# Attention steps in other places: the context product ahead of the query transposes, in a fused sampling, attention and expert kernel

## The chip, the cores and the metric

One core of a Trainium2 chip. The metric is the device time of one execution in microseconds. All data are float32. Below, PE is TensorE (PEld its weight loads), DVE is VectorE, ACT is ScalarE, POOL is GpSimd (it issues the gathers) and SP is SyncE (it issues the other DMAs).

## The reference

The input is 32 images of 64 channels, 128x128 pixels. Three layers follow, cut to what matters here:

```python
# 1: deformable sampling, 1024 query points an image, 8 sample points a query
q_feat = bilinear_sample(fm, ref); queries = q_feat @ W_q.T
off = (gelu(layer_norm(q_feat @ W_o1 + b_o1)) @ W_o2 + b_o2) * 4
sampled = bilinear_sample(fm, ref + off * scale)          # data-dependent gather
attn = softmax(q . k / sqrt(dh)); h = sum(attn * v)       # over the 8 points
# 2: linear attention over the 1024 tokens, 4 heads of 32
q, k, v = split(rmsnorm(layernorm(h)) @ w_qkv)            # k, v with 4 memory tokens
q = softmax(q, over d) * SCALE;  k = softmax(k, over n)
context = einsum('bhdn,bhen->bhde', k, v)
out = einsum('bhde,bhdn->bhen', context, q)
h = h + rmsnorm(out @ w_out + b_out) + x
# 3: mixture of experts, top 2 of 16, all 16 computed and gated
h = h + layernorm(x + sum(topk_w * expert(x)))
```

The context does not need the softmax of q; only the product of context and q does.

## The kernel before, in words

The 32 images are worked in 16 pairs; the two images lie side by side in the partitions. `body(i)` has 16 steps g, 8 tiles of 128 queries for each image of pair i. In each step every engine runs a list written out by hand: the samples of tile g of pair i (weighted corners `wbuf` on DVE, `sample_T` and `sample_kv` on PE, copies on ACT, `scores` on DVE), the experts of tile g of pair i-1 (`gate_inputs`, `inputs_T`, `up`, `relu`, `down`, `output`), and pieces of three generators that are resumed with `next` at fixed spots:

- `side`: in steps 0 to 7 `chunk(i+1, g)`, which transposes an image chunk of the next pair (`xa<-img`, L391) into `rows` and interpolates the query features (L413); from step 8 `queries(i+1)`, the projections (L427), GELU and offsets that end in `idx` and in the corner weights. POOL gathers the next pair's samples once `idx` is there.
- `attn`: `attention(i-1, 1)`, the second image of the pair before, from step 1; `attention(i, 0)` from step 9. Both end by the seventh step.
- `fin`: the last layer norm of an image's output, from steps 0 and 8.

Below, steps 0 to 7 of a body are its first half and 8 to 15 its second. SP loads image chunks (L302), stores corner maps (L325) as soon as ACT has copied a chunk's last rows (a wait at L308) and stores outputs (L331); a load stands behind the store ahead of it.

**Places.** The attention has six resumptions in each step on each engine, so place p is spot p mod 6 of the step p//6 after its first: places 12 to 17 are step 3 or 11, 18 to 23 step 4 or 12, 24 to 29 step 5 or 13. The six spots on PE are: after `sample_T`, after the first `up`, after `output`, after `sample_kv`, after the second `up`, at the end. On ACT: after the `sampT` and `yT` copies, after the first `relu`, after the `moe` copy, after the `kv_sb` copy, after the second `relu`, at the end. On DVE: with `gate_inputs`, with the next tile's samples, alone, with the average over values (`attend`, every fourth step), with `scores`, and with `scores`, `side` and `fin`. Engines run in order: a wait in a piece holds all that stands behind it. `side` is resumed five times in steps 0 to 7 and twice in steps 8 to 15 on PE and ACT, and twice a step on DVE.

The attention's pieces pass through one PSUM tile `cb`; each use is filled once (`cb_filled`) and emptied once (`cb_emptied`) in a fixed order, f0+1 to f0+14. On PE: transposes of `xn` (place 4), keys (6), queries (7), the maxima `d33` (9), keys and values (10, 12), query transposes `qs` (14), context `ek`, `va` (15, L539 and L540), its transpose `cmT` (18), `wout` (19), `ms` with `qnT` (20, L554), `x2` transposes (30), gates (31) and their transpose (37). DVE: centre (0), norms (1, 2), key maximum (7), query maximum (9, L1207), query sum and scaling (12, L1212), context scaling (16, L1218), residual (19), squares' sum (22, L1227), second norm, `h1` and `cen` (24), third sum (26, L1239), `x2` (28), top 2 (32, L1251), gates (34). ACT: square (1), seed (2, L741 to L744), copies `xnT` (4), `ek` (6), `qs` (7), `emem` (9), `ek` and `va` (10, 12), exponential of `qs` between them (11), `qnT` (14), `cm` (18), `ms` (19), square and `cen` from the output (20), seed (23), square of `cen` (25), seed (27), `x2end` (29), `xnT` (30), `lg` (31), exponential (34), `gT` (37). Line 391 is the helper `transpose`, 715 `copy`, 718 `square`, 1051 `tt`.

## Time and profile before

| | before |
|---|---|
| median of 3 runs | 3686.06 us (3676.38 to 3691.97) |
| the profiled execution | 3682.74 us, span 3680.9 us |
| PE, PEld, DVE busy | 3183.1, 2752.9, 2797.9 us |
| ACT, POOL busy | 2127.1, 2253.4 us |
| granted TensorE clock | 0.952 of 2.4 GHz in the mean |

"Granted clock" 1.00 is 2.4 GHz and 0.50 is 1.2 GHz; a value between is a stretch with both. "Idle before" in brackets is the time an engine stood still ahead of an instruction, with what released it. The chain that ended last is followed back from the last instruction. Times of a timeline are from the span's start. Steps are bounded by the starts of `sample_T` (L458) on PE.

### The profile page before, as it was taken

What the parts mean: (1) busy time and instruction counts of PE and PEld (TensorE: products, weight loads), DVE (VectorE), ACT (ScalarE), POOL (GpSimd) and SP (SyncE); (2) the same over time, 40 slices, a digit from 0 to 9 for tenths busy, and PEclk for the clock granted to TensorE, in tenths of its full rate; (3) what the DMA queues carried; (4) which work ended last, traced back from release to release, by engine and by line L of the source; (5) the groups of instructions that cost most, each with busy time, mean ns of one, the idle gap of its engine ahead of it and who ended that gap; (6) DMA issues with size and microseconds to landing.
All of it is one profiled execution on the core that took longest, in us unless ns stands there. A gap on an engine that the chain in (4) does not pass through costs nothing.

```text
span 3680.9 us, 90047 instructions
## 1 busy us (share of the span) xinstructions
PE 3183.1 (86%) x36896; PEld 2752.9 (75%) x36896; DVE 2797.9 (76%) x4768; ACT 2127.1 (58%) x4401; POOL 2253.4 (61%) x2052
## 2 busy tenths in 40 slices
PE   2475989989898988989899898989899898998887
PEld 1355878778787877878787787878778787877776
DVE  1148788887878878787887878788787878878863
ACT  1233656656565665657566665756566575655554
POOL 0177777666665757666675766667576666757700
PEclk9977999999999999999999999999999999999999
DMA  4694956748394764839376583938567393843300
GB/s 147 213 328 128 288 165 216 232 143 275 100 306 128 227 214 151 269 103 309 121 232 207 166 261 116 305 114 255 178 186 241 123 302 110 262 149 97 89 4 7
DMA packets 681990, 686.98 MB, mean 187 GB/s; under 512 B 76156, under 2 KB 599408, under 8 KB 665072
## 3 DMA queue, kind: packets, MB, share of 16 engines
q1 hardware_dynamic: 583280, 412.66, 36.6%
q0 software_dynamic: 98304, 268.57, 22.7%
q8 instruction: 296, 4.85, 0.5%
q14 instruction: 110, 0.90, 0.1%
HBM read 406.34 MB, written 274.73 MB: 185 GB/s over the span
## 4 chain that ended last, share of the span: by engine, by line
PE 50%; DVE 24%; ACT 11%; DMA 5%; issue 4%; SPq 3%; POOL 3%; DVEq 0%; POOLq 0%; ACTq 0%
PE hb L603 10%; PE yb L618 9%; PE st L458 6%; ACT hid L919 5%; DVE kv_sb L1051 5%; DMA img<-x_dram 5%; PE xa L391 5%; PE hb L476 4%; DVE wbuf L1051 4%; PE cb L391 3%; POOL gath L368 3%; PE xt L391 2%; PE xa L413 2%; DVE xg L1051 2%; PE cb L539 2%
## 5 line engine op out<-in xcount | busy, mean ns | idle before, releaser
L368 POOL DMA_INDIRECT gath<-corner_map,idx x2048 | 2253.2, 1100 | 1235.8 <-issue 614.9
L1051 DVE TENSOR_TENSOR wbuf<-gath,w 128x1024 f32<-128x1024 f32 x512 | 617.1, 1221 | 162.2 <-PE st L458 97.0
L919 ACT ACTIVATE hid<-hb 128x1024 f32<-128x1024 f32 x512 | 524.9, 1025 | 323.5 <-PE hb L603 313.8
L603 PE MATMUL hb<-xgT,w 64*128 64x128 f32 x8192 | 619.1, 293 | 101.6 <-ACT kv_sb L715 101.6
L603 PEld LDWEIGHTS hb<-xgT,w 64*128 64x128 f32 x8192 | 533.2, 196 | 199.7 <-issue 198.2
L618 PE MATMUL yb<-hid,w 128*64 128x128 f32 x8192 | 578.5, 283 | 92.9 <-ACT hid L919 44.8
L618 PEld LDWEIGHTS yb<-hid,w 128*64 128x64 f32 x8192 | 453.5, 139 | 179.5 <-ACT hid L919 102.3
L458 PE MATMUL st<-id_sb,wbuf 128*128 128x128 f32 x3328 | 433.2, 282 | 21.5 <-DVE wbuf L1051 21.5
L391 PE MATMUL xa<-id_sb,img 128*128 128x128 f32 x2048 | 351.2, 298 | 112.5 <-DVE outb L1401 58.6
L715 ACT ACTIVATE rows<-xa 128x512 f32<-128x512 f32 x512 | 306.7, 599 | 209.6 <-PE xa L391 208.2
L458 PEld LDWEIGHTS st<-id_sb,wbuf 128*128 128x128 f32 x3328 | 371.3, 144 | 51.9 <-issue 26.3
L391 PEld LDWEIGHTS xa<-id_sb,img 128*128 128x128 f32 x2048 | 246.0, 153 | 170.4 <-issue 84.3
L1051 DVE TENSOR_TENSOR xg<-gates,x 128x512 f32<-128x512 f32 x512 | 340.2, 687 | 33.4 <-PE xt L391 31.2
L715 ACT ACTIVATE sampT<-st 128x512 f32<-128x512 f32 x256 | 152.3, 595 | 362.3 <-PE st L458 362.3
L391 PE MATMUL xt<-id_sb,xg 128*128 128x128 f32 x2048 | 328.0, 285 | 2.0 <-DVE xg L1051 2.0
L476 PE MATMUL hb<-wkv,sampT 64*128 64x128 f32 x4096 | 319.0, 299 | 9.7 <-ACT sampT L715 6.4
L476 PEld LDWEIGHTS hb<-wkv,sampT 64*128 64x128 f32 x4096 | 268.8, 200 | 57.1 <-issue 50.1
L715 ACT ACTIVATE xgT<-xt 128x512 f32<-128x512 f32 x512 | 307.2, 600 | 6.0 <-PE xt L391 6.0
L715 ACT ACTIVATE kv_sb<-hb 128x1024 f32<-128x1024 f32 x256 | 261.6, 1022 | 81.3 <-PE hb L476 80.9
L391 PEld LDWEIGHTS xt<-id_sb,xg 128*128 128x128 f32 x2048 | 249.8, 149 | 18.4 <-issue 6.1
L1051 DVE TENSOR_TENSOR kv_sb<-kv_sb,q_sb 128x512 f32<-128x512 f32 x256 | 176.8, 691 | 18.6 <-ACT kv_sb L715 18.1
L1146 DVE TENSOR_REDUCE sc<-kv_sb 128x64 f32<-128x512 f32 x256 | 175.3, 685 | 4.5
(192 smaller groups left out, 4131.6 us busy)
## 6 DMA issues: line engine op xcount, KB each, us to landing
corner_map<-rows SPq DMA_DIRECT2D x224, 1024.0 KB
img<-x_dram SPq DMA_DIRECT2D x128, 1024.0 KB
gath<-corner_map,idx POOLq DMA_INDIRECT x2048
corner_map<-rows SPq DMA_DIRECT2D x32, 960.0 KB
out_dram<-outb SPq DMA_DIRECT2D x32, 256.0 KB, 3.6
interp_sb<-interp_dram SPq DMA_DIRECT2D x1, 1024.0 KB
w<-w_dram SPq DMA_DIRECT2D x1, 512.0 KB
w<-w_dram SPq DMA_DIRECT2D x2, 252.0 KB
```

Source lines behind the costliest of these rows:

```text
L368: pool.indirect_dma_start(gath[s][:, p, :], None, corner_maps[par].rearrange("y x c -> (y x) c"), bass.IndirectOffsetOnAxis(idx[par][:, g, ...
L391: return nc.tensor.transpose(dst, src, id_sb[:, :])
L413: last = mm(xa[j * C:(j + 1) * C, q * QR:(q + 1) * QR], rows[k % 2][:, j, 1 + y0 + r, :], interp_sb[:, (2 * qy + r) * QR:(2 * qy + r + 1) ...
L458: last = mm(st[:, (2 * h + q) * 128:(2 * h + q + 1) * 128], wbuf[h][:, k, 2 * q:2 * q + 2, :].rearrange("p s c -> p (s c)"), id_sb[:, :], ...
L476: last = mm(hb[:, b * 512 + q * 128:b * 512 + (q + 1) * 128], sampT[g % 2][half, q * 128:(q + 1) * 128], wkv[half, :], start=True, stop=True)
L539: mm(cb[:, 0:HID + 1], ek[:, t, :], va[:, t, :], start=(t == 0), stop=False)
L603: last = mm(hb[:, a * 512 + n * F:a * 512 + (n + 1) * F], w1[half, 4 * h + n, :], xgT[half, 4 * h + n, :], start=True, stop=True)
L618: last = mm(yb[a * C:(a + 1) * C, 0:128], w2[:, e * C:(e + 1) * C], hid[:, a, n, :], start=(h == 0 and n == 0), stop=(h == 1 and n == 3))
L715: return nc.scalar.activation(dst, src, ACT.Copy)
L919: nc.scalar.activation(hid[:, :, :, :].rearrange("p a n f -> p (a n f)"), hb[:, :], ACT.Relu).then_inc(h_relu, 1)
L1051: return V.tensor_tensor(out_, a, b, op)
L1146: V.reduce_sum(sc[:, g % 4, :, :].rearrange("p s h -> p (s h)"), kv_sb[:, 0, :].rearrange("p (n d) -> p n d", d=DH), AX).then_inc(scored, 1)
```

## The change

Only the order of the three programs changes. The idle places between pieces are rewritten as `idle(n)` with other numbers. The places that move, before and after:

| engine | piece | before | after |
|---|---|---|---|
| PE | context product | 15 | 15 |
| PE | query transposes `qs` | 14 | 19 |
| PE | `cmT`, `wout`, `ms` | 18, 19, 20 | 20, 21, 22 |
| PE | gates, gates transposed | 31, 37 | 32, 38 |
| ACT | first square | 1 | 0 |
| ACT | `xnT` | 4 | 5 |
| ACT | `qnT` | 14 | 19 |
| ACT | `cm`, `ms`, square and `cen` | 18, 19, 20 | 20, 21, 23 |
| ACT | second seed, square of `cen` | 23, 25 | 24, 27 |
| ACT | third seed, `x2end` | 27, 29 | 28, 28 |
| ACT | `lg`, `gT` | 31, 37 | 32, 38 |
| DVE | second norm piece | 2 | 1 |
| DVE | query maximum | 9 | 7 |
| DVE | query sum and scaling | 12 | 14 |
| DVE | residual | 19 | 21 |
| DVE | third sum, `x2` | 26, 28 | 25, 26 |
| DVE | top 2 | 32 | 33 |

The context product now waits for use f0+6 to be emptied and the query transposes for f0+7; it was the other way round. `side` is resumed five times in every step on PE and ACT, and `queries` is spread to suit: PE's three projections go from the 1st, 2nd and 3rd resumption of two a step to the 3rd and 5th of step 8 and the 2nd of step 9; ACT's copies of them from the two of step 8 and the first of step 9 to the 4th of step 8 and the 1st and 2nd of step 9; `hT` goes one later in step 11; the rest stays where it was. On DVE the corner weights follow `idx` without an end of step between them, and the last two additions of `finish` come one resumption later.

The core of the diff, PE first:

```diff
+                yield from idle(2)
                 for t0, nt in QO:
 
                     pe.wait_ge(xa_emptied, n * XA_USES + u)
...
                     last.then_inc(xa_filled, 1)
+                    yield from idle((2, 2, 10)[u - XA_USES + 5])
                     u += 1
-                    yield
-                yield
-                yield
-                yield
...
                     last.then_inc(cb_filled, 1)
-                    yield from idle(2)
+                    yield from idle((2, 3)[u])
+
+                pe.wait_ge(cb_emptied, f0 + 6)
+                for t in range(TILES):
+                    mm(cb[:, 0:HID + 1], ek[:, t, :], va[:, t, :], start=(t == 0), stop=False)
+                mm(cb[:, 0:HID + 1], emem[:, :], mvT[:, :], start=False, stop=True).then_inc(cb_filled, 1)
+                yield from idle(4)
 
                 pe.wait_ge(qn_ready, i * 2 + j + 1)
-                pe.wait_ge(cb_emptied, f0 + 6)
...
                 last.then_inc(cb_filled, 1)
-                yield
-
-                pe.wait_ge(cb_emptied, f0 + 7)
-                for t in range(TILES):
-                    mm(cb[:, 0:HID + 1], ek[:, t, :], va[:, t, :], start=(t == 0), stop=False)
-                mm(cb[:, 0:HID + 1], emem[:, :], mvT[:, :], start=False, stop=True).then_inc(cb_filled, 1)
-                yield from idle(3)
+                yield from idle(1)
 
                 pe.wait_ge(cb_emptied, f0 + 8)
                 transpose(cb[:, 0:128], cmT[:, :]).then_inc(cb_filled, 1)
-                yield
...
                     last = mm(cb[:, t * 2 * C:(t + 1) * 2 * C], qnT[:, t * 128:(t + 1) * 128], ms[:, :], start=True, stop=True)
                 last.then_inc(cb_filled, 1)
-                yield from idle(10)
+                yield from idle(8)
...
                 last.then_inc(cb_filled, 1)
-                yield
+                yield from idle(2)
...
                         sample_T(i, g)
-                    if g < TILES:
-                        next(side, None)
+                    next(side, None)
                     next(attn, None)
                     if not first:
...
+                yield from idle(3)
                 if past(n, S2, -S2):
                     act.wait_ge(k_used, n * S2 - S2)
...
+                    yield from idle((2, 1, 2)[u - XA_USES + 5])
                     u += 1
-                    yield
...
-                yield
 
                 act.wait_ge(cen_ready, n2 + 1)
                 square(sq[:, :, :], cen[:, :, :]).then_inc(sq_done, 1)
-                yield
+                yield from idle(2)
 
...
-                    yield
+                    yield from idle((1, 1)[u])
                     if u == 0:
                         act.wait_ge(qmax_done, i * 2 + j + 1)
                         nc.scalar.activation(qs[:, :, :], qs[:, :, :], ACT.Exp).then_inc(eq_done, 1)
-                    yield
-
-                act.wait_ge(cb_filled, f0 + 7)
+                    yield from idle((1, 6)[u])
+
+                act.wait_ge(cb_filled, f0 + 8)
                 copy(qnT[:, :], cb[:, :]).then_inc(cb_emptied, 1)
-                yield from idle(4)
+                yield from idle(1)
...
                 square(sq[:, :, :], two[:, :, 0, :])
                 copy(cen[:, :, :], two[:, :, 1, :]).then_inc(cb_emptied, 1)
-                yield from idle(3)
+                yield from idle(1)
 
                 act.wait_ge(dev_ready, n3 + 2)
...
-                yield from idle(2)
+                yield from idle(3)
 
                 act.wait_ge(cen_ready, n2 + 2)
...
-                yield from idle(2)
+                yield from idle(1)
...
                 rsqrt_seed(st8[:, 8, :], st8[:, 9, :], st8[:, 10, :], st8[:, 11, :], LN_SCALE,
                            eps_sb[:, 1:2]).then_inc(seed_ready, 1)
-                yield from idle(2)
 
                 act.wait_ge(x2_ready, i * 2 + j + 1)
                 link(copy(x2end[j][:, :], x2[j][:, :, C - 1]))
...
-                yield END
...
-                yield END
 
                 dve.wait_ge(seed_ready, n3 + 1)
...
-                yield from idle(5)
+                yield from idle(6)
...
-                yield from idle(2)
 
                 dve.wait_ge(cb_emptied, f0 + 3)
                 yield from link(V.reduce_max(qst[:, 0, :], qs[:, :, :], AX))
                 tt(qs[:, :, :], qs[:, :, :], bc(qst[:, 0, :], HD), ALU.subtract).then_inc(qmax_done, 1)
-                yield from idle(3)
+                yield from idle(7)
...
-                yield from idle(4)
-
-                dve.wait_ge(cb_filled, f0 + 8)
+                yield from idle(2)
+
+                dve.wait_ge(cb_filled, f0 + 7)
                 yield from link(V.reciprocal(rs[:, 0:1], cb[:, HID:HID + 1]))
...
-                yield from idle(3)
+                yield from idle(5)
 
                 tt(xln[:, :, :], xln[:, :, :], hj, ALU.add)
-                yield from idle(3)
+                yield from idle(1)
 
                 dve.wait_ge(cb_emptied, f0 + 11)
...
-                yield from idle(2)
+                yield from idle(1)
 
...
-                yield from idle(2)
+                yield from idle(1)
-                yield from idle(4)
+                yield from idle(7)
...
-                yield END
+                yield from idle(2)
...
```

## Rows read from the trace of the kernel before

**Rows 1.** The page's chain that ended last, shares of the span by engine.
```profile
PE 50%; DVE 24%; ACT 11%; DMA 5%; issue 4%; SPq 3%; POOL 3%; DVEq 0%; POOLq 0%; ACTq 0%
```

**Rows 2.** Busy time by stretch: steps 4, 5, 11, 13, then a whole pair (9 to 8).
```profile
core 0: us, PE busy (x) PEld busy (x) DVE busy (x) ACT busy (x) POOL busy (x), PEclk, DMA share, GB/s
1700.55:1714.32 13.77, 13.30 (x173) 11.91 (x170) 11.77 (x17) 9.87 (x23) 11.03 (x10) 1.00 0.99 311
1714.32:1726.18 11.86, 11.76 (x160) 10.44 (x157) 9.42 (x16) 8.81 (x21) 5.41 (x6) 1.00 1.05 307
1576.65:1597.10 20.45, 16.17 (x150) 14.02 (x149) 13.81 (x21) 8.85 (x15) 4.27 (x4) 0.83 0.34 130
...
1609.65:1623.16 13.51, 9.12 (x110) 7.69 (x108) 12.36 (x23) 6.64 (x17) 10.50 (x10) 1.00 0.35 98
...
1549.93:1761.89 211.96, 192.20 (x2308) 167.77 (x2306) 173.76 (x295) 132.10 (x275) 139.61 (x128) 0.97 0.64 201
```

**Rows 3.** Table of waits: engine, line waited for, total us, times, longest.
```profile
DVE rs L1218 <- PE cb L540: 117.1, 32, 5.7
...
PE cb L391 <- DVE qs L1051: 66.9, 18, 13.8
...
ACT st L741 <- DVE st L1228: 53.9, 15, 5.9
```

**Rows 4.** Timeline of step 11, PE and DVE: start, us, instruction, idle before.
```profile
1585.83 1.97 PE L391 MATMUL cb<-id_sb,qs 128*128 128x128 f32 x8 [3.42 <-DVE qs L1051]
...
1590.37 2.05 PE L539 MATMUL cb<-va,ek 128*128 128x129 f32 x16
...
1592.87 0.17 DVE L1218 RECIPROCAL rs<-cb 128x1 f32<-128x1 f32 x1 [4.82 <-PE cb L540]
```

**Rows 5.** Busy time by stretch, behind the gaps of steps 11 and 13.
```profile
1585.80:1590.40 4.60, 4.57 (x29) 4.12 (x29) 2.25 (x2) 1.51 (x2) 0.00 (x0) 0.54 0.01 4
...
1618.00:1622.00 4.00, 2.84 (x36) 2.30 (x36) 3.05 (x6) 3.21 (x10) 3.25 (x3) 1.00 0.35 97
```

**Rows 6.** Timeline of step 13, ACT and PE.
```profile
1614.00 0.43 PE L629 MATMUL yb<-b2bd,gT 128*128 128x64 f32 x2 [1.29 <-ACT yT L715]
...
1617.43 0.63 ACT L718 ACTIVATE qs<-cen 128x512 f32<-128x512 f32 x1 [2.57 <-DVE cen L1063]
1618.32 1.09 PE L618 MATMUL yb<-hid,w 128*64 128x128 f32 x16 [2.12 <-ACT moe L715]
```

**Rows 7.** Chain in order of time: input transposes and key/value product, slow and fast.
```profile
1587.80 0.85 PE xt L391 x4
1588.66 1.78 PE hb L476 x16
...
1648.21 1.09 PE hb L476 x16
```

**Rows 8.** Timeline of step 3: query transposes at full clock and ACT's copy.
```profile
1689.78 1.04 PE L391 MATMUL cb<-id_sb,qs 128*128 128x128 f32 x8
...
1690.85 1.02 ACT L715 ACTIVATE qnT<-cb 128x1024 f32<-128x1024 f32 x1 [0.17 <-PE cb L391]
```

**Rows 9.** Timeline of steps 4 to 7, ACT, DVE, PE and SP.
```profile
1707.51 0.59 ACT L715 ACTIVATE cen<-cb 128x512 f32<-128x512 f32 x1
1710.34 0.68 DVE L1227 TENSOR_REDUCE st<-qs 128x8 f32<-128x512 f32 x1
...
1720.91 1.25 SPq L302 DMA_DIRECT2D img<-x_dram  x1
1724.80 5.00 SPq L325 DMA_DIRECT2D corner_map<-rows  x2
1725.12 1.12 PE L413 MATMUL xa<-interp_sb,rows 128*64 128x32 f32 x32
1729.54 0.66 PE L391 MATMUL xa<-id_sb,img 128*128 128x128 f32 x4 [1.40 <-DMA img<-x_dram]
1729.92 4.14 SPq L302 DMA_DIRECT2D img<-x_dram  x1
...
1741.82 0.60 PE L391 MATMUL xa<-id_sb,img 128*128 128x128 f32 x4
```

103 lines of the change are left out of this document (47 added, 56 removed).

## Prediction

> **What bounds the kernel now.** I read the page first, then the steps of one pair in the middle of the run, then the table of waits, then the timelines of the steps in which the waits lie. The chain that ended last is half TensorE, a quarter VectorE, 11% ScalarE [rows 1]: no engine is the bound alone. One pair takes 211.96 us, in which TensorE is busy 192.20 and VectorE 173.76 [rows 2]; TensorE works through its list and is held where the list reaches a product of VectorE or ScalarE too soon. Two steps stand out: 11 with 20.45 us for 16.17 of TensorE work, and 13 with 13.51 for 9.12. Steps 4 and 5 hold hardly any idle time (13.30 of 13.77, 11.76 of 11.86) [rows 2]. So the room is in the second half of a pair (steps 8 to 15), and the first half (0 to 7) has little to give.
>
> The waits say what step 11 is. VectorE waits 117.1 us, 32 times, for the context product, once in each attention, and TensorE 66.9 us, 18 times, for the normalised queries `qs` [rows 3]. In step 11 TensorE stands 3.42 us at place 14, the query transposes, until `qs` is done; 8 transposes follow, and the context product starts only at 1590.37. VectorE, done with its samples, waits 4.82 us at place 16 for it, with the scores and the next pair's offsets queued behind [rows 4]. VectorE is idle 20.45-13.81 = 6.6 us in this step [rows 2], most of it here. Behind the 3.42 us gap the granted clock was 0.54 for 4.6 us, that is mostly the 1.2 GHz level, while behind a gap of 2.12 us in step 13 it stayed at 1.00 [rows 5, 6]: the first wait costs more than its length.
>
> Step 13 is a second kind: ScalarE, which works in order, stands still. Its second seed, at place 23, waits for VectorE's `st` 53.9 us in 15 times, 3.6 each [rows 3], and its square at place 25 waits 2.57 us for `cen`; the small copies `yT` and `moe` are queued behind, and TensorE waits 1.29 and 2.12 us for them [rows 6].
>
> **The change part by part.** No instruction is added or taken away, so durations stand; only the order on TensorE, ScalarE and VectorE moves. POOL's and SP's programs stay.
>
> Step 11. The context product no longer stands behind the queries: what it needs is copied at place 12. From 1582.41 (1585.83-3.42) TensorE goes straight on. Saved there: the 3.42 us gap, the 1.97 us of transposes, which move to step 12 [rows 4], and the slow clock on the next two groups, 1.78-1.09 = 0.7 us on the key/value product [rows 7] and about half of 0.85, 0.4 us, on the transposes before it: 6.5 us. VectorE makes `qs` at place 14 instead of 12, behind the samples, some 2.4 us later than the 1585.8 of now; the context, at 1582.4+0.5+1.1+2.05+0.3 = 1586.4, is there before it, and the 4.82 us go.
>
> Step 12. The transposes now stand at place 19, where they take 1.04 us at full clock, and the next product at place 20 waits for ScalarE's copy of them, 1.02 us [rows 8], which itself is behind a ReLU: 0.4 us of stall. Cost 1.4 us, so the gain is 5.1. The interpolation weights of the next pair's samples move on VectorE from step 12 into step 11; no cover is needed, since the same work precedes the same average of values.
>
> Step 13. The seed goes from place 23 to 24, behind the `yT` copy, and the square from 25 to 27, behind `moe` and the key/value copy: TensorE's 1.29 and 2.12 us go. What is late next is VectorE, which asks for the square at place 25 when ScalarE reaches it at 27. By the timeline ScalarE has copied the keys just when `cen` is ready, so here that wait is under 1 us, and the scores and the next inputs queued behind it still come in time. I take 3 us of the 3.4. Steps 11 to 13 then come to 8 us less. In 14 pairs: 14 x 8 = 112 us.
>
> Steps 8 to 10, edits with one answer. The query projections move two places later within their steps; ScalarE's first square moves ahead of a ReLU of steps 1 and 9, in which TensorE waits for a key/value copy anyhow; on VectorE two passes over the query scores come ahead of the GELU, whose exponential ScalarE then awaits longer, with the last input copy of step 10 behind it, which is used a step later. Nothing; without that cover 1 us a pair either way, 15 in all. The finish's last two adds go one place later, so the output's store and, behind it on SP, two loads for the next pair's first chunks are issued part of a step later in step 10; they are used five steps on.
>
> Steps 3 to 5: here the change costs. Step 3 loses the transposes (0.9 us; no wait stands there), step 4 takes them with a 0.5 us stall. Worse, ScalarE's copy of the projected output goes from place 20, done at 1708.1, to 23, the end of the step, near 1714; VectorE asks for it at place 22 and in this half is there at 1710.34 [rows 9]. It waits near 4 us, with the scores queued behind, and all that follows slips by some 5 us. At place 28 ScalarE then takes the last seed and at once waits for `x2`, with the row copy of the image chunk queued behind. That copy comes some 3.4 us later, and TensorE's interpolation, now at 1725.12, and SP's store, now at 1724.80, wait for it; the next load is queued behind that store [rows 9]. TensorE loses 2.7 us in step 5. Against 0.9-1.5-2.7 = -3.3 us stand 0.4 us in step 1 (the earlier square) and the wait for an image in step 6, 1.40 us in this pair [rows 9], of which I let 0.6 absorb the slip: net cost 2.3 us; 15 pairs: 35 us.
>
> Whether the new gap in step 5 also halves the clock is open. It would be near 2.2 us long; a gap of 2.12 us left the clock at 1.00, one of 3.42 did not [rows 4, 5, 6]. It is nearest to the first, so I take nothing; at the other end it is 1 to 2 us a pair, up to 30 us in all. The Trainium skill (TensorE: Matmul & The Clock Gate, Part 1) has the throttled state as the default, and activity as what releases it. By that rule the change may lose in step 5 in the coin in which it gains in step 11, and the sum would be 47 us in place of 77; the gaps of 2.12 and 3.42 us agree with it, both with activity around them.
>
> Sum: 112-35 = 77 us. The profiled execution took 3682.74 us (span 3680.9), so 3606; the median of the runs shown, 3686.06, lies 3.3 above it, and I say 3610. That is 2.1% under the median. A measurement of this kernel can tell about 0.5%, 18 us, from no change.
>
> **The rivals.** *A larger gain (3558 to 3575).* If the slip of step 5 is taken up by the image wait and by VectorE's slack in the first half, the 112 us remain: 3682.7-112 = 3571. For it: the DMA engines' busy share is 0.99 and 1.05 in steps 4 and 5 [rows 2], so that half may be paced by them. Against: the row copy feeds that very queue. Chance 0.17.
>
> *Nothing (3668 to 3704).* VectorE's busy time does not fall, and each new wait at places 22, 25 and 26 is VectorE waiting for a ScalarE that comes later. If the gap of step 11 only moves on to steps 12 and 13, the second half gains 3 us: 14 x 3 - 35 = 7 us. Here belongs too that the context product still waits for something where it now stands, so that the change does not do what it says. For it: the 3.6 us of ScalarE behind VectorE [rows 3] show how tightly they follow each other. Against: at full load VectorE arrives last in steps 12 and 13. Chance 0.15.
>
> *Slower (3705 to 3770).* One mechanism: in step 5 ScalarE, in order, stands before `x2` and holds the row copy, hence SP's store and the load behind it. If that load lands late in the saturated half, TensorE waits for the image in steps 6 and 7, some 4 us each, on top of the 2.7 us and of 2 us for the clock: 12.7 us a pair, 15 x 12.7 - 112 = 78 us slower, 3761. It decides from 112/15 = 7.5 us a pair. Against: the load of 1720.91 was awaited until 1729.54, 8.6 us; the one of 1729.92 at that rate lands 3.3 us ahead of its use at 1741.82 [rows 9], and that use slips as well. Chance 0.12.
>
> **How the numbers follow.** My forecast, 3575 to 3645, has 0.52; 0.04 lies between it and no change. Then 0.17, 0.15 and 0.12. The time is that of the likeliest case. The range 3560 to 3690 takes in most of the larger gain, the 30 us of the clock and the 15 of steps 8 to 10, and most of no change; it leaves out the slower case and little else. Faster by over 0.5%: 0.52+0.17+0.04 = 0.73; same 0.15; slower 0.12.
>
> **What would show it.** Right: VectorE's wait for the context product falls from 117.1 us to under 20 and TensorE's for `qs` to near nothing; step 11 takes about 14 us at a clock near 1.0, step 13 about 11; in the first half VectorE newly waits 3 to 5 us at the reduction of place 22 (line 1227 now), and TensorE about 2 us before the interpolation of step 5. Wrong: a step 11 as long as now, or steps 12 and 13 longer by what it loses. Steps 4 and 5, 25.6 us now, longer by 8 us or more would be the slower case, and not longer at all the larger gain.

## The result, and the profile after

| | before | after |
|---|---|---|
| median | 3681.22 us (3675.76 to 3691.97, 4 runs) | 3514.32 us (3512.73 to 3516.06, 4 runs) |
| ratio | | 0.954, interval 0.9514 to 0.9566 |
| span of the profiled execution | 3680.9 us | 3513.4 us |
| granted TensorE clock, mean | 0.952 | 0.982 |

The change takes 167 us, 4.6%, off the time. I had said 76 us (3610 against 3686) and 3560 to 3690: the sign was right, the size less than half of the true one, and the result lies 46 us under my range.

The page of the kernel after: its head, the busy times, and the chain that ended last.

```profile
span 3513.4 us, 90046 instructions
...
PE 3111.8 (89%) x36896; PEld 2676.5 (76%) x36896; DVE 2794.4 (80%) x4768; ACT 2124.3 (60%) x4401; POOL 2354.5 (67%) x2052
...
PE 50%; DVE 21%; ACT 15%; issue 5%; POOL 5%; DMA 3%; SPq 2%; ACTq 0%; POOLq 0%; DVEq 0%
```

TensorE does the same 36896 products in 3111.8 us instead of 3183.1. The products are the same ones in other places, and the mean granted clock is higher (0.982 against 0.952), so I read these 71 us of TensorE's time as clock; how much of it lies on the path that ends last, the page does not say. VectorE's work did not change; on the chain ScalarE has taken a part of its share [rows 1].

The table of waits of the kernel after: engine, line waited for, us in total, times, longest.

```profile
DVE st L1212 <- ACT cen L710: 84.7, 17, 11.1
...
PE hb L601 <- ACT kv_sb L710: 59.2, 94, 2.6
...
PE xa L413 <- ACT rows L710: 35.8, 30, 1.8
...
DVE rs L1203 <- PE cb L530: 19.6, 16, 2.5
...
PE xa L391 <- DMA img<-x_dram: 16.1, 13, 2.9
```

The wait that I aimed at, VectorE's for the context product, fell from 117.1 to 19.6 us [rows 3], and TensorE's for `qs` from 66.9 us in 18 times [rows 3] to 6.3 in one. The first row is new: VectorE now waits for `cen` at place 22. Whether it costs anything is for the experiments. The second row is one I had passed over. Two rows of the kernel before answer to it and to the last one:

```profile
PE hb L603 <- ACT kv_sb L715: 101.6, 118, 4.0
...
PE xa L391 <- DMA img<-x_dram: 24.8, 26, 2.7
```

The second `up` product of a step stands behind ScalarE's copy `kv_sb`. It waited 101.6 us in all, and now 59.2.

Busy time by stretch, steps 1, 5, 9, 11, 12 and 13 of one pair of the kernel after. Columns: start and end; length, busy us and count of PE, PEld, DVE, ACT and POOL; granted clock; DMA share; GB/s.

```profile
1587.75:1601.86 14.11, 12.27 (x163) 10.94 (x161) 12.25 (x24) 10.29 (x25) 11.06 (x11) 1.00 0.96 309
...
1644.97:1659.09 14.12, 12.07 (x160) 10.43 (x157) 11.96 (x22) 9.60 (x25) 8.18 (x8) 1.00 1.03 320
...
1694.39:1706.65 12.26, 10.02 (x118) 8.66 (x116) 11.10 (x23) 7.70 (x19) 9.52 (x10) 1.00 0.34 97
...
1719.05:1733.18 14.13, 13.32 (x143) 11.33 (x141) 13.74 (x22) 8.37 (x15) 5.61 (x6) 1.00 0.68 234
1733.18:1746.36 13.18, 12.46 (x139) 11.00 (x138) 12.84 (x24) 7.23 (x13) 8.57 (x7) 1.00 0.18 55
1746.36:1756.53 10.17, 9.05 (x111) 7.70 (x109) 9.83 (x18) 6.95 (x18) 8.04 (x8) 1.00 0.34 97
```

The same view of the kernel before, steps 1 and 9 (steps 11 and 13 are in [rows 2]):

```profile
1655.10:1671.30 16.20, 13.75 (x163) 12.36 (x161) 12.56 (x25) 10.43 (x25) 12.55 (x13) 0.89 0.90 289
...
1761.89:1777.48 15.59, 12.61 (x118) 10.94 (x117) 13.29 (x27) 8.77 (x22) 11.93 (x13) 0.79 0.33 96
```

**Where the time came from.** Mean length of each step over pairs 2 to 14 (13 pairs; pair 0, which has no pair before it, pair 1 and pair 15 are apart), us:

| step | 1 | 3 | 4 | 5 | 6, 7 | 8 | 9 | 11 | 12 | 13 | 14 |
|---|---|---|---|---|---|---|---|---|---|---|---|
| before | 16.20 | 15.12 | 13.77 | 11.86 | 25.50 | 9.95 | 14.86 | 20.86 | 12.55 | 14.01 | 11.02 |
| after | 14.11 | 14.25 | 14.73 | 14.17 | 24.80 | 10.76 | 12.27 | 14.13 | 13.18 | 10.17 | 11.27 |
| change | -2.1 | -0.9 | +1.0 | +2.3 | -0.7 | +0.8 | -2.6 | -6.7 | +0.6 | -3.8 | +0.2 |

Steps 0, 2, 10 and 15 differ by 0.1 at most. That is -12.0 us a pair (-0.4 in the first half, -11.6 in the second), 155.5 us in 13 pairs. Pair 0 gives 10.6 us more and the end from pair 15 on 4.2; pair 1 and the start take 2.8 back. Sum 167.5, the difference of the spans.

Step 11 did what I said, 6.7 us against 6.5. The sum is wrong because steps 1 and 9 give 4.7 us a pair, of which I had counted 0.4. The experiments ask why.

My theory after this reading: the order gives what step 11 shows, and a second, separate gain comes from TensorE's clock behind the gap before the second `up` of steps 1 and 9, which the earlier first square cuts. The rivals: the order gives the whole gain and steps 1 and 9 only follow it; or the gain there is the spread of the queries or the seeds; or it is the square's shorter way to `kv_sb` and not the clock.

### The profile page after: what moved, and what is told of

Its sections match the earlier page's. It is cut to its first block, busy times and chain, and to the rows that moved or that the text cites. A ratio compares the mean times of both kernels' runs of the same rounds, so it can differ in the third digit from the quotient of the medians.

```text
span 3513.4 us, 90046 instructions
## 1 busy us (share of the span) xinstructions
PE 3111.8 (89%) x36896; PEld 2676.5 (76%) x36896; DVE 2794.4 (80%) x4768; ACT 2124.3 (60%) x4401; POOL 2354.5 (67%) x2052
## 4 chain that ended last, share of the span: by engine, by line
PE 50%; DVE 21%; ACT 15%; issue 5%; POOL 5%; DMA 3%; SPq 2%; ACTq 0%; POOLq 0%; DVEq 0%
PE hb L601 10%; PE yb L616 9%; PE st L460 7%; ACT hid L913 6%; PE hb L478 5%; POOL gath L368 5%; DVE kv_sb L1041 4%; PE xa L391 4%; DVE wbuf L1041 4%; PE xt L391 3%; PE xa L413 3%; DMA img<-x_dram 2%; ACT kv_sb L710 2%; PE cb L552 2%; PE cb L529 2%
## 5 line engine op out<-in xcount | busy, mean ns | idle before, releaser
L368 POOL DMA_INDIRECT gath<-corner_map,idx x2048 | 2354.3, 1150 | 974.6 <-issue 625.1
L601 PE MATMUL hb<-xgT,w 64*128 64x128 f32 x8192 | 591.4, 284 | 59.2 <-ACT kv_sb L710 59.2
L601 PEld LDWEIGHTS hb<-xgT,w 64*128 64x128 f32 x8192 | 507.6, 188 | 155.6 <-issue 153.9
L616 PE MATMUL yb<-hid,w 128*64 128x128 f32 x8192 | 569.5, 280 | 57.4 <-ACT hid L913 43.4
L616 PEld LDWEIGHTS yb<-hid,w 128*64 128x64 f32 x8192 | 445.5, 137 | 141.1 <-ACT hid L913 101.4
L478 PE MATMUL hb<-wkv,sampT 64*128 64x128 f32 x4096 | 307.3, 290 | 34.9 <-ACT hid L913 32.2
L391 PE MATMUL xt<-id_sb,xg 128*128 128x128 f32 x2048 | 318.1, 278 | 6.6 <-DVE xg L1041 6.4
L478 PEld LDWEIGHTS hb<-wkv,sampT 64*128 64x128 f32 x4096 | 260.0, 193 | 82.8 <-issue 80.8
L391 PEld LDWEIGHTS xt<-id_sb,xg 128*128 128x128 f32 x2048 | 234.6, 143 | 27.6 <-DVE xg L1041 11.5
L413 PE MATMUL xa<-interp_sb,rows 128*64 128x32 f32 x4096 | 154.5, 230 | 35.8 <-ACT rows L710 35.8
```

The lines of the kernel that those rows point to most:

```text
L368: pool.indirect_dma_start(gath[s][:, p, :], None, corner_maps[par].rearrange("y x c -> (y x) c"), bass.IndirectOffsetOnAxis(idx[par][:, g, ...
L391: return nc.tensor.transpose(dst, src, id_sb[:, :])
L413: last = mm(xa[j * C:(j + 1) * C, q * QR:(q + 1) * QR], rows[k % 2][:, j, 1 + y0 + r, :], interp_sb[:, (2 * qy + r) * QR:(2 * qy + r + 1) ...
L478: last = mm(hb[:, b * 512 + q * 128:b * 512 + (q + 1) * 128], sampT[g % 2][half, q * 128:(q + 1) * 128], wkv[half, :], start=True, stop=True)
L601: last = mm(hb[:, a * 512 + n * F:a * 512 + (n + 1) * F], w1[half, 4 * h + n, :], xgT[half, 4 * h + n, :], start=True, stop=True)
L616: last = mm(yb[a * C:(a + 1) * C, 0:128], w2[:, e * C:(e + 1) * C], hid[:, a, n, :], start=(h == 0 and n == 0), stop=(h == 1 and n == 3))
```

## The experiments

Twelve kernels, in three batches. Each batch has its own runs of the kernel before, medians 3685.49, 3677.36 and 3678.81 us, and the ratios are to those.

| kernel | what it is | median | ratio and interval |
|---|---|---|---|
| e1 (e1_order) | before + the new order of context product and query transposes | 3584.62 | 0.9724, 0.9702 to 0.9745 |
| e2 (e2_fill) | before + useless products in two gaps | 3621.44 | 0.9815, 0.9792 to 0.9837 |
| e3 (e3_square) | before + the first square one place earlier | 3615.83 | 0.9806, 0.9781 to 0.9832 |
| u (u_order) | after - the new order | 3605.20 | 0.9782, 0.9758 to 0.9807 |
| e4 (e4_spread) | before + the spread query projections | 3670.72 | 0.9983, 0.9966 to 0.9999 |
| e5 (e5_seeds) | before + ScalarE's seeds and square moved | 3681.16 | 1.0012, 1.0 to 1.0024 |
| e6 (e6_order_square) | e1 + e3 | 3534.59 | 0.9612, 0.9596 to 0.9628 |
| e7 (e7_seeds_full) | e5 + VectorE's pieces and `x2end` to suit | 3633.86 | 0.9871, 0.9851 to 0.989 |
| s1 (a_square1) | after, first square back at place 1 | 3535.37 | 0.9607, 0.9591 to 0.9623 |
| x29 (a_x2_29) | after, `x2end` back at place 29 | 3503.21 | 0.9527, 0.9511 to 0.9543 |
| both (a_both) | x29, and ScalarE's `cen` copy one place earlier | 3504.73 | 0.9531, 0.9515 to 0.9547 |
| perj (a_perj) | after, the late pieces at other places for each image | 3514.60 | 0.9552, 0.9536 to 0.9568 |

The key to them is this table, from each kernel's profiled execution: the mean length of four steps over pairs 2 to 14, and in brackets in how many of the 13 pairs the granted clock of that step was below 0.95.

| | step 1 | step 9 | step 11 | step 13 |
|---|---|---|---|---|
| before | 16.20 (13) | 14.86 (13) | 20.86 (13) | 14.01 (6) |
| e1 | 15.80 (8) | 14.21 (10) | 14.28 (0) | 13.36 (7) |
| e2 | 14.56 (0) | 13.01 (0) | 20.05 (13) | 13.79 (4) |
| e3 | 14.11 (0) | 13.18 (1) | 20.47 (13) | 13.68 (2) |
| e4 | 16.19 (13) | 13.31 (7) | 20.65 (13) | 13.72 (3) |
| e5 | 15.64 (8) | 14.61 (12) | 20.69 (13) | 10.38 (0) |
| e6 | 14.11 (0) | 13.08 (0) | 14.21 (0) | 13.25 (6) |
| e7 | 16.40 (13) | 13.76 (6) | 20.74 (13) | 10.40 (0) |
| s1 | 15.64 (8) | 13.23 (7) | 13.85 (0) | 10.17 (0) |
| u | 14.11 (0) | 12.27 (0) | 20.24 (13) | 10.25 (0) |
| after | 14.11 (0) | 12.27 (0) | 14.13 (0) | 10.17 (0) |

**The order alone (e1), and all but the order (u).** The core of e1's edit; ScalarE's and VectorE's counts follow it, and ScalarE's `qnT` copy goes to place 19:

```diff
+                pe.wait_ge(cb_emptied, f0 + 6)
+                for t in range(TILES):
+                    mm(cb[:, 0:HID + 1], ek[:, t, :], va[:, t, :], start=(t == 0), stop=False)
+                mm(cb[:, 0:HID + 1], emem[:, :], mvT[:, :], start=False, stop=True).then_inc(cb_filled, 1)
+                yield from idle(4)
 
                 pe.wait_ge(qn_ready, i * 2 + j + 1)
-                pe.wait_ge(cb_emptied, f0 + 6)
+                pe.wait_ge(cb_emptied, f0 + 7)
...
-                pe.wait_ge(cb_emptied, f0 + 7)
-                for t in range(TILES):
-                    mm(cb[:, 0:HID + 1], ek[:, t, :], va[:, t, :], start=(t == 0), stop=False)
```

> The kernel before with the core of the change alone: the context product at place 15 with the query transposes at 19 behind it, and what must follow them (qnT 19, cm 20, ms 21, output copy 22 on ACT); all other pieces stay where they were. Theory A (the order is one part among several; step 13's waits and the clock of steps 1 and 9 belong to other parts): step 11 falls by 6 to 7 us, steps 12 to 14 change by less than 2 us together, steps 1 and 9 do not change, steps 3 to 5 get 1 to 2 us longer: 4 to 6 us a pair, 60 to 90 us in all, about 3600. Rival (the order carries nearly the whole gain, the rest is ornament): 140 us or more, 3540 or less. VectorE's wait for the context product falls from 117.1 us to under 20 by both.

> The kernel after with the core undone: query transposes at 14 and context product at 15 again, qnT, cm, ms and the output copy at 14, 18, 19, 20, the query scaling on VectorE at 12; all other moved pieces stay moved (squares, seeds, x2, queries, finish, query maximum at 7). If the parts add up: gain over before is 167 us less what the order alone gives, so some 80 us, about 3600. Theory A in steps: step 11 back near 20 us, step 13 short as after (10 to 11 us), steps 1 and 9 short as after (14.1 and 12.3 us), and steps 3 to 5 no longer than before because the output copy is at place 20 again. Rival (the parts need each other: without the order the other moves only shift waits): within 20 us of before.

Measured: e1 gains 2.8%, 101 us; taking the order out of the whole change costs 2.4% (0.9782 against 0.954), 89 us. Step 11 is 6.6 us shorter with e1 and 6.1 longer with u. That is 13 x 6.6 = 86 of the 101 us (of 112 in the profiled execution, the fastest of its four); most of the rest is clock in steps 1, 9 and 13 (table). In u, step 6 has the low clock in 10 of 13 pairs, in the kernel before in none, and takes 1.1 us more than after: some 15 of its 89 us. One part of my expectation for u failed. I had said that steps 3 to 5 would be no longer than before, as the output copy is back at place 20, but step 5 takes 14.17 us as in the kernel after (see the price in step 5 below). So step 11 is worth what I priced, but the order is not the whole gain.

**The first square (e3, s1) and useless products (e2).** In steps 1 and 9 of the kernel before, ScalarE runs the attention's first square at place 1, behind the first ReLU. e3 moves that one instruction of 0.63 us to place 0, ahead of the ReLU, and nothing else:

```diff
-                yield
                 act.wait_ge(cen_ready, n2 + 1)
                 square(sq[:, :, :], cen[:, :, :]).then_inc(sq_done, 1)
-                yield
+                yield from idle(2)
```

e2 leaves the order as it is and puts 8 needless products of TensorE ahead of the second `up` of steps 1 and 9 (the profile counts 16, two for each float32 product). It does more work than the kernel before, and its sums go into an unused part of `yb`:

```diff
+                if h == 1 and sampled and g % TILES == 1:
+                    for n in range(FILL):
+                        mm(yb[:, 256:384], id_sb[:, :], id_sb[:, :], start=False, stop=False, skip_group_check=True)
```

> The kernel before with ScalarE's first square of the attention at place 0 instead of 1, nothing else. Theory: VectorE no longer waits 0.4 us for it in step 1, the variance is 0.5 us earlier, the gap of TensorE ahead of the second up of step 1 falls from 2.45 us to under 2, and with that the clock of step 1 stays at 1.00: step 1 gets about 2 us shorter, 15 times: 25 to 30 us. Step 9 does not change, since its square waits for VectorE anyway. Rival (the gain of step 1 comes from VectorE's second norm piece that moved from place 2 to 1): under 8 us.

> The kernel before with 8 products of the identity with itself, which nobody reads, put on TensorE ahead of the wait for the key/value copy in steps 1 and 9, some 1.7 us of extra work inside the idle time of 2.5 to 3 us that stands there. Clock theory (the gap as such costs nothing that could be had back, but it halves the granted clock, and that costs 1.2 to 2 us in what follows): the granted clock of steps 1 and 9 rises from about 0.88 to 1.00, steps 1 and 9 with 10 get 1.2 to 2 us shorter although TensorE does more, 29 of them: 35 to 55 us less, about 3640. Rival (the steps after got shorter because VectorE and ScalarE deliver earlier, and the clock only records it): no change within 5 us, or a little slower, 3686 to 3695.

> The kernel after with ScalarE's first square back at place 1. Theory: the gap of step 1 is again over 2.4 us and the clock falls there to about 0.89, as before the change: step 1 about 16 us, 1.5 to 2 us a pair; step 9 gets 0.5 to 1.5 us longer, since its idle time stands in one piece again, though the later query projections shorten it by 0.8: 30 to 50 us more than after, 3545 to 3565. Rival (in the whole change the square no longer matters, since the other moves close the gaps): less than 10 us.

Measured: e3 gains 70 us, 1.9%, and e2, with more work, 64 us. Both are more than I had expected (25 to 30, and 35 to 55), and I had said that e3 would leave step 9 as it is; it takes 1.7 us off it. In s1 the square goes back to place 1 in the changed kernel, and 21 us are lost (25 by the ratios), less than the 30 to 50 of my theory and more than the 10 of the rival; steps 1 and 9 are low again in 8 and 7 pairs. The timeline of TensorE in step 9 of the kernel before, and the granted clock of the 3 us that begin there (the third number from the end):

```profile
1559.71 2.08 PE L603 MATMUL hb<-xgT,w 64*128 64x128 f32 x16 [2.98 <-ACT kv_sb L715]
```

```profile
1559.71:1562.71 3.00, 3.00 (x21) 2.78 (x22) 2.90 (x7) 1.26 (x2) 1.79 (x2) 0.50 0.19 61
```

The same step of e3:

```profile
1529.78 1.16 PE L476 MATMUL hb<-wkv,sampT 64*128 64x128 f32 x16 [1.23 <-ACT hid L918]
1530.87 1.09 PE L618 MATMUL yb<-hid,w 128*64 128x128 f32 x16
1533.63 1.16 PE L603 MATMUL hb<-xgT,w 64*128 64x128 f32 x16 [1.66 <-ACT kv_sb L715]
```

```profile
1533.63:1536.60 2.97, 2.88 (x36) 2.52 (x38) 2.87 (x7) 2.15 (x4) 1.76 (x2) 1.00 0.28 83
```

TensorE idles as long in the two, 1.23+1.66 = 2.89 against 2.98 us. But in e3 the square stands ahead of the ReLU, the products before the gap come 1.23 us later, and the idle time is in two pieces. The second `up` starts 9.8 us after the start of the step in both kernels, so here the square's place shortens no way to `kv_sb`. The clock stays at 1.00, and `up` takes 1.16 us, not 2.08. And e2, with the gap filled:

```profile
1751.62 2.05 PE L601 MATMUL yb<-id_sb 128*128 128x128 f32 x16
1754.58 1.16 PE L607 MATMUL hb<-xgT,w 64*128 64x128 f32 x16 [0.91 <-ACT kv_sb L719]
```

The filling takes 2.05 us of time that was idle anyway. It shows that the clock alone is enough: the order, and what waits for what, are those of the kernel before, and only the idle stretch is cut. Of the 4.7 us that steps 1 and 9 give in the change, that leaves 1.2 to all the rivals together. Steps 1 and 9 together fall by 3.5 us a pair, 45 us in 13 pairs. Beyond those, step 11 is 0.8 us shorter: in 10 of its 13 pairs its clock is 0.91 and not 0.83. In e3 step 1 gains 0.5 us more than in e2, the part that is no clock: there the second `up` starts 9.6 us after the start of the step instead of 10.1, and the gap ahead of it shortens, as in the kernel after, from 2.45 to 1.55 us.

**The queries' spread (e4).** Only the projections of `queries` and their copies move:

```diff
                     last.then_inc(xa_filled, 1)
+                    yield from idle((2, 2, 10)[u - XA_USES + 5])
                     u += 1
-                    yield
...
-                    if g < TILES:
-                        next(side, None)
+                    next(side, None)
```

> The kernel before with the queries' pieces alone spread as in the change (five resumptions in every step on PE and ACT; the projections two places later, hT one later). Theory (the gain of steps 8 and 9 comes from the first square, as its run alone showed): steps 8 and 9 change by less than 1 us together, all within 10 us of before. Rival (the projections' later place fills the idle time of step 9 and keeps the clock): step 9 and 10 some 1.5 us shorter, 20 us or more in all.

Measured: 0.9983, 7 us, hardly to be told from nothing. My theory, under 1 us in steps 8 and 9 together, holds as a sum (0.7 less) and not step by step. Step 9 is 1.6 us shorter, half of it by clock (low in 7 pairs of 13 instead of all), but step 8 is 0.8 longer, as in the kernel after, and step 1 as before. So the spread has its place in the -2.6 of step 9: e3 reaches 13.18 there, and the kernel after, with both, 12.27; it gives back nearly as much in step 8.

**The seeds (e5, e7).** e5 moves ScalarE's seeds and the square of `cen` as the change does, and leaves VectorE and `x2end` where they were. e7 moves those too. The four waits that change in e5, ahead of the second seed, the square, the third seed and `x2end`:

```diff
-                yield from idle(3)
+                yield from idle(4)
...
-                yield from idle(2)
+                yield from idle(3)
...
-                yield from idle(2)
+                yield from idle(1)
...
-                yield from idle(2)
+                yield from idle(1)
```

In e7 the last of them is taken out, and on VectorE the third sum and `x2` go from places 26 and 28 to 25 and 26:

```diff
-                yield from idle(2)
+                yield from idle(1)
...
-                yield from idle(2)
+                yield from idle(1)
...
-                yield from idle(4)
+                yield from idle(6)
```

> The kernel before with four pieces of ScalarE later, nothing else: second seed 24 instead of 23, square of cen 27 instead of 25, third seed 28 instead of 27, x2end stays at 29. Theory: the small copies yT and moe are no longer behind a wait, TensorE's 1.29 and 2.12 us in step 13 go: step 13 from 14.0 to about 10.5 us, step 14 the same; in the first half step 5 gets no more than 0.5 us longer, as VectorE is not late there: 3 to 3.5 us a pair, 40 to 50 us in all, about 3640. Rival (step 13 got short in the change only because VectorE came into it 5 us earlier): step 13 above 13 us, less than 15 us in all.

> The kernel before with the later seeds and all that belongs to them in the change: second seed 24, square of cen 27, third seed 28 and x2end at 28 on ScalarE, third sum 25 and x2 26 on VectorE; output copy at 20, order and first square as before. Theory: step 13 10.3 us, step 14 back from 15.9 to 11.3 us, as x2 is ready before the next step; step 5 14.2 us and step 6 somewhat longer: a gain of 0.5 to 1.5 us a pair, 3655 to 3672. Rival (step 14 stays long without the order, because VectorE is late for it): 3680 or more.

Measured: e5 gives nothing (1.0012) where I had expected 40 to 50 us; e7 gives 45 us and comes to 3634 where I had expected 3655 to 3672. Both shorten step 13 by 3.6 us, which is more than my 3. Steps 13 and 14 of e5, by stretch, and TensorE in step 14:

```profile
1827.99:1838.37 10.38, 9.19 (x111) 7.73 (x109) 10.17 (x18) 5.68 (x12) 8.05 (x8) 1.00 0.30 90
1838.37:1854.24 15.87, 13.51 (x130) 11.82 (x128) 10.06 (x26) 7.73 (x18) 12.21 (x13) 0.78 0.33 100
```

```profile
1842.17 0.66 PE L391 MATMUL cb<-id_sb,x 128*128 128x128 f32 x4 [1.83 <-ACT x L715]
```

In e5 `x2` is late, TensorE's transposes of it wait 1.83 us, and step 14 takes 14.82 us in the mean instead of 11.02: the whole gain of step 13 is handed on one step. Part of it is clock, which is low in step 14 in 7 of 13 pairs (12.98 us in each of the others). Step 5 gets 1.4 us longer (13.30), where I had allowed 0.5. With VectorE's third sum and `x2` one and two places earlier (e7) step 14 stays at 11.09. A piece of a chain gains only when the next piece is moved with it. e7's step 5 takes 14.12 us against 11.86, the cost that I had foreseen there, but steps 6 and 7 give 0.9 back, so the first half costs 1.5 us a pair. The gain is the 3.6 of step 13 less this 1.5, and 1.1 from step 9, where the low clock came in 6 pairs instead of 13 though nothing in that step was moved.

**Order and square together (e6).**

The square's part of it, beside e1's edit as it stands above:

```diff
-                yield
...
-                yield
+                yield from idle(2)
```

> The kernel before with two parts of the change: the order with what must follow it (as in the run of the order alone) and the first square at place 0. Theory (these two carry all, the seeds' later places give back in steps 5 and 6 what they gain in step 13): about as fast as the whole change, 101+66 = 167 us less than before, 3505 to 3525; step 1 14.1, step 9 about 12.4 to 13.2, step 11 14.2, step 13 13.3, step 5 11.9 us. Rival (the seeds are needed beside the order): 3540 or more.

Measured: 144 us, where e1 and e3 alone sum to 101+70 = 171. They overlap by 27 us, and the result lies above the 3505 to 3525 that I had added up. Steps 1 and 9 hold 0.95 us a pair of the overlap, 12 us: e1, with no edit to these steps, already has the low clock there in 18 of 26 cases instead of 26, and a fall that has gone cannot be taken away again. Another 0.3 and 0.2 a pair lie in steps 11 and 13, where e3 alone also has fewer or shorter stretches of low clock; the rest I can't place. From e6 to the whole change are 20 to 26 us more (by the medians and by the ratios): step 13 gives 3.1 a pair, step 5 takes back 2.2.

**The price in step 5 (x29, both, perj).** The timeline of the end of step 4 and of step 5 of the kernel after, DVE, ACT and PE:

```profile
1443.22 0.69 DVE L1212 TENSOR_REDUCE st<-qs 128x8 f32<-128x512 f32 x1 [4.76 <-ACT cen L710]
...
1447.59 0.17 DVE L1057 SCALAR_TENSOR_TENSOR st<-st 128x8 f32<-128x8 f32 x1 [1.77 <-ACT st L739]
...
1455.48 0.21 ACT L710 ACTIVATE x2end<-x 128x8 f32<-128x8 f32 x1 [1.16 <-DVE x L1041]
1455.84 0.58 ACT L710 ACTIVATE rows<-xa 128x512 f32<-128x512 f32 x1
...
1456.47 1.14 PE L413 MATMUL xa<-interp_sb,rows 128*64 128x32 f32 x32 [1.77 <-ACT rows L710]
```

The last links are those of the prediction: `x2` late, ScalarE in order before it, the row copy behind, and the interpolation 1.77 us late. The first link, the late `cen`, is not. The same stretch of u, in which the output copy is at place 20 and `cen` in time:

```profile
1677.90 0.68 DVE L1212 TENSOR_REDUCE st<-qs 128x8 f32<-128x512 f32 x1
...
1686.17 0.17 DVE L1057 SCALAR_TENSOR_TENSOR st<-st 128x8 f32<-128x8 f32 x1 [5.67 <-ACT st L739]
...
1694.05 0.21 ACT L710 ACTIVATE x2end<-x 128x8 f32<-128x8 f32 x1 [1.16 <-DVE x L1041]
...
1695.04 1.15 PE L413 MATMUL xa<-interp_sb,rows 128*64 128x32 f32 x32 [1.77 <-ACT rows L710]
```

VectorE does not wait for `cen` there; it waits 5.67 us instead of 1.77 for the second seed, which stands at the later place 24 in both kernels (L1057 is the first instruction that needs it), and from there on the two run alike: the same 1.16 and 1.77 us. e7, which moves the seeds, the square and `x2` and not the output copy, has TensorE's wait for the row copy at 35.8 us in 30 times, as u and the kernel after have, and step 5 at 14.12 us. e1, which moves the output copy and not these, has VectorE wait 60.1 us for `cen` and step 5 at 11.95. So the 2.3 us of step 5 come from the later places of the seeds, the square and `x2end`, and the wait for `cen` costs nothing there.

Three kernels try to take the price away. x29 puts `x2end` behind the row copy; "both" adds the copy of `cen` one place earlier; perj gives these late pieces their old places in the first half and keeps the new ones in the second. The edit of x29:

```diff
+                yield from idle(1)
                 act.wait_ge(x2_ready, i * 2 + j + 1)
                 link(copy(x2end[j][:, :], x2[j][:, :, C - 1]))
-                yield from idle(2)
+                yield from idle(1)
```

> The kernel after with x2end and the ones copy of ScalarE at place 29 (end of the step) instead of 28, where the image's row copy is queued behind its wait for x2. Theory: TensorE's wait of 1.8 us before the interpolation of step 5 goes, SP's store is issued as much earlier, step 5 falls from 14.2 to about 12.3 us: 25 to 30 us less than after, about 3487. Rival (the late VectorE holds step 5 by another product anyway, or the DMA sets the first half): less than 8 us.

> As the one before (x2end at 29), and ScalarE's copy of the projected output at place 22 instead of 23, so that VectorE's wait of 4.8 us for it in the first half gets about 1 to 1.7 us shorter. Theory: VectorE's chain in step 5 comes earlier and step 5 falls to about 11.9 us, as it was before the change, so 30 to 35 us less than after, about 3482; ScalarE has the second row copy of step 4 behind the output copy, which may cost 0.5 us. Rival (that row copy is the more urgent): slower than x2end at 29 alone.

> The kernel after, in which the later places of the output copy, the seeds, the square of cen, the third sum and x2 hold for the first image of a pair alone (steps 12 and 13); for the second image (steps 4 and 5) they stand as in the run of the order alone. Theory: step 13 stays at 10.2 us and step 5 falls from 14.2 to about 12 us; step 6 may give back some by waiting for its image: 10 to 25 us less than after, 3490 to 3504, level with or ahead of the run with x2end at 29. Rival (the image load sets steps 5 to 7 whatever the order): within 5 us of that run, about 3500.

Measured: 3503.2, 3504.7 and 3514.6 us, where I had expected 3487, 3482 and 3490 to 3504. x29 shortens step 5 by 1.7 us and lengthens step 6 by 1.1. "both" has step 5 at 12.50 us, exactly as x29: the earlier `cen` gives nothing, as said above. perj has the old step 5, 11.95 us, and yet gains nothing, for its step 6 takes 16.49 in the mean. One pair of perj, step 6 by stretch, and TensorE at its start:

```profile
1652.56:1671.30 18.74, 15.17 (x180) 13.22 (x177) 9.00 (x22) 8.76 (x17) 14.48 (x15) 0.91 0.96 316
```

```profile
1658.00 0.66 PE L391 MATMUL xa<-id_sb,img 128*128 128x128 f32 x4 [3.47 <-DMA img<-x_dram]
```

Its waits for an image sum to 37.8 us in 21 times, against 16.1 in 13 after. Steps 5 to 7 together take 37.4 us before, 39.0 after, 38.3 in x29, 39.5 in perj. In these kernels time saved in step 5 is spent waiting for the image in step 6, and behind such a wait the clock can fall too (0.91 here; low in 4 of 13 pairs of perj). But the loads alone do not explain it. e6 has the output copy, the seeds and `x2` of its second image at the places of perj, the same step 5 (11.95 us), and takes 37.3 us for steps 5 to 7, with 24.2 us of image waits. Something else that perj keeps from the change and e6 lacks (the spread of the queries, the later additions of `finish`, `xnT`) makes its image come later; no run tells which.

x29 is the fastest kernel measured, 174 us below the kernel before in its batch. Whether it beats the change is not settled: its runs (3498.0 to 3504.7) lie below those of the change (3512.7 to 3516.1), but the two were not measured in one batch, and the two intervals of the ratio overlap.

## Why the prediction was wrong in size

Point by point, by its own steps, in us a pair.

| step of the prediction | said | measured |
|---|---|---|
| step 11 | -6.5 | -6.7 |
| step 12 | +1.4 | +0.6 |
| step 13 | -3 | -3.8 |
| steps 8 to 10, "Nothing" | 0 | -1.9 |
| step 1 | -0.4 | -2.1 |
| step 3 | -0.9 | -0.9 |
| step 4 | +1.5 | +1.0 |
| step 5 | +2.7 | +2.3 |
| wait for the image, steps 6 and 7 | -0.6 | -0.7 |
| clock in step 5 | no fall | low in 1 pair of 13 |

**The step that failed** is the pair of sentences on steps 1 and 9: "ScalarE's first square moves ahead of a ReLU of steps 1 and 9, in which TensorE waits for a key/value copy anyhow" and "Nothing". The wait indeed stays. But the wait was not its only cost, since the products behind it ran at half the clock, and I had read the clock only of steps 4, 5, 11 and 13 [rows 2]. The view by stretch over all 16 steps would have shown 0.89 for step 1 and 0.79 or 0.88 for step 9 beside 0.83 for step 11. My -0.4 in step 1 is the 0.5 by which the second `up` starts earlier; the other 1.6 is the clock. In step 9 e2 shows 1.85 us a pair with the gap merely filled. By e3 this term alone is worth 70 us; inside the whole change, by s1, 21 us, because the other parts remove some of the same falls.

**The argument by the length of a gap** failed with it. I ranked the gaps (2.12 us: clock 1.00; 3.42 us: 0.54) and took the new one to be nearest to the harmless one. The harmless one is not: in the kernel before itself the clock is low behind the gap of 2.12 us of step 13 in 6 of 13 pairs, and I had read one of the other seven. The pair before the one that I read:

```profile
1405.71 1.98 PE L618 MATMUL yb<-hid,w 128*64 128x128 f32 x16 [2.12 <-ACT moe L715]
```

These products take 1.98 us, and 1.09 in [rows 6]. And the gap of 2.45 us in step 1 has the low clock in 13 of 13 pairs. That a fall came there in only one pair was luck. The new gap there is 1.77 us long, and it is followed by the low clock in 1 of 13 pairs of the kernel after, in none of e7 and s1, and in 10 of 13 pairs of u, where step 6 pays for it with 15.1 us instead of 13.4. Step 6 of one pair of u, by stretch:

```profile
1696.12:1711.23 15.11, 15.01 (x179) 13.50 (x176) 9.37 (x23) 8.43 (x17) 11.54 (x11) 0.89 0.97 301
```

The length alone does not decide it (below).

**Step 5 is right in size and wrong in its cause.** I said 2.7 us and it is 2.3. But I derived the slip from ScalarE's late output copy, for which VectorE would wait near 4 us. That wait is there (4.76 us) and costs step 5 nothing: u has no such wait and the same step 5, e1 has the wait and the old step 5. The later places of the seeds, the square and `x2end` make the slip; the seeds and the square I had priced only in step 13, and `x2end` only as what hands the slip on. That the two sizes agree is luck.

**Step 12 and step 13** were mis-sized by 0.8 us each to the same side. In step 12 TensorE's busy time rises by 0.8 us (11.65 to 12.46 in one pair of each kernel), but its idle time falls from 0.90 to 0.72: my 1.0 us for the transposes is close, and my 0.4 us of stall came to nothing. In step 13 I had not counted the falls of the clock, in 6 of 13 pairs before and none after. They are worth 0.5 us a pair (14.6 us with a fall, 13.5 without); the other 3.3 are close to the 3.4 us of the two waits.

**The count of pairs.** I took 14 pairs for the second half and 15 for the first, and nothing for pair 0 and the end; they gave 10.6 and 4.2 us, 15 in all.

Together: steps 1 and 8 to 10 make 3.6 of the missing 6.3 us a pair, steps 12 and 13 1.6, step 4 0.5, step 5 0.4, steps 11, 6 and 7 0.3; step 14 takes 0.2 back. In 13 pairs that is 82 us. My own terms come to 74 us in these 13 pairs (77 in 14 and 15), pair 0 and the end add 15, and pair 1 and the start take 3 back: 168 us, the measured difference.

**What was right.** Of what I named to show it: the waits for the context (117.1 to 19.6) and for `qs`, step 11 at 14.1 us and clock 1.00, a new wait of VectorE at place 22 (84.7 us in 17 times, 4.76 in the step shown; I said 3 to 5), though not the cost that I hung on it, and 1.77 us of TensorE before the interpolation (I said 2). Steps 4 and 5 together are 3.3 us longer, so neither of the rivals for the first half came in. Yet the total is below even the larger gain of my first rival (3558 to 3575), and for another reason than it gave: the image wait takes up hardly more of the slip than the 0.6 that I had let it.

## What to carry to other kernels

Before pricing an edit, list the granted clock of every stage, not only of the stages that the edit is aimed at, and of every repetition, since one pair can differ from the next. Where it is low behind a gap, cutting, splitting or filling that gap can be worth the slow products behind it (here it was, in e2 and e3), and an edit that "moves into a wait anyhow" can be among the dearest in the change. Gains that come from the same clock falls do not add: measure them alone and together. A new wait in the profile is not yet a cost: compare a kernel that has it with one that has not, and see whether the stage gets longer. And when a piece of a chain over in-order engines is moved, look at who takes its product next, for without that one's move the time only shows up a step later.

## What the runs showed of the hardware

**The same gap does and does not lower the clock.** In e1 nothing is changed in step 1, and TensorE's work and gap there are those of the kernel before. Step 1 in four pairs in a row of e1, by stretch:

```profile
993.62:1009.76 16.14, 13.69 (x164) 12.29 (x161) 12.57 (x25) 10.39 (x25) 12.48 (x13) 0.89 0.91 283
1199.80:1214.44 14.64, 12.19 (x163) 10.90 (x160) 12.24 (x23) 10.22 (x25) 11.29 (x12) 1.00 0.94 302
1403.17:1419.33 16.16, 13.70 (x163) 12.31 (x160) 12.57 (x25) 10.42 (x25) 12.51 (x13) 0.89 0.91 289
1609.45:1624.11 14.66, 12.20 (x164) 10.91 (x161) 12.28 (x23) 10.22 (x25) 11.30 (x12) 1.00 0.97 303
```

The second `up` in step 1, first in the kernel before, then in the last of these four of e1:

```profile
1665.22 2.08 PE L603 MATMUL hb<-xgT,w 64*128 64x128 f32 x16 [2.45 <-ACT kv_sb L715]
```

```profile
1619.58 1.16 PE L603 MATMUL hb<-xgT,w 64*128 64x128 f32 x16 [2.46 <-ACT kv_sb L715]
```

One gap of 2.45 us is followed by products at 1.2 GHz (2.08 us), one of 2.46 by the same at 2.4 GHz (1.16 us). A fall costs 1.5 us here, and 3.0 in two other pairs of e1, in which the low clock lasts longer. e7 has both outcomes behind a gap of 2.98 us in step 9: 6 pairs low, 7 not. Over all the profiles the count rises with the length, but not evenly: behind 1.54 us (step 1 of after, e3, e6 and u) 0 of 52 pairs; behind 1.77 (step 5) 1 of 13 in after, 0 in e7 and s1, 10 in u; behind 2.12 (step 13 before) 6; behind 2.45 (step 1) 13 before and 8 in e1 and s1; behind 3.42 (step 11 before) 13. What tips one over I can't say; in the rows shown I see nothing that differs but when in time the step falls. The Trainium skill (TensorE: Matmul & The Clock Gate, "HAM oscillation — how this bites in real kernels") describes a loop in which the idle wait of every iteration sends the engine back to its low clock. Steps 1, 9 and 11 of the kernel before are such a loop, 13 of 13 pairs each. The same page's Part 1 says that the number of slow products differs between runs of one kernel; here it differs between the pairs of one run.

**The kernel with the fewest falls also varies little.** The four runs of the kernel after lie within 3.3 us. Those of e1, where falls come and go from pair to pair, lie within 18 us, those of e2 within 21 and those of the kernel before within 16. That the falls are the cause is not shown: with four runs each the spread is itself uncertain, and "both", with no fall in steps 1, 9, 11 and 13, lies within 12.5. It also bounds what one profiled execution tells: that of e1 is the fastest of its four runs (3570.5, median 3584.6), that of e2 the slowest (3636.3, median 3621.4).
